# A decoder layer on eight cores: the late weight, rhs and context preparation moved into the attention slots

### What does this kernel compute?

```python
# 1. differential attention: 16 maps of 32 dims, 8 heads of 64 dims, causal
q, k, v = x @ Wq.T, x @ Wk.T, x @ Wv.T
q, k = rotary(rmsnorm(q)), rotary(rmsnorm(k))
a = softmax(causal(q @ k.T / sqrt(32)))            # 16 maps
o = layernorm((a[map 0] - lam * a[map 1]) @ v) * (1 - LAMBDA_INIT)
x = x + o @ Wproj.T
# 2. cross attention with the context (1024 x 512), then up, relu, down (W1, W2: 512 x 512)
X = LN(Q + softmax(Q @ ctx.T / sqrt(512)) @ ctx)
x = x + LN(relu(X @ W1.T + b1) @ W2.T + b2 + X)
# 3. int8 product: rows of lhs and columns of rhs (512 x 512) scaled by their largest value
x = x + (round(lhs / ls) @ round(rhs / rs)) * ls * rs
```

### Which lines change?

- The six late halves leave steps 3 to 8 and are made in slots 14, 16, 48, 50, 54 and 56. Their matrices are loaded from slots 3, 18 and 51 on, so the products of tile 0 wait for them themselves.
- The rhs chain leaves steps 6 to 11 and is spread over slots 36 to 47; its TensorE part writes the bank of the products in place of bank 7.
- The context halves move from slots 3 to 33 (one tile every 4 slots) to slots 21 to 43 (one every 3).
- What these parts are staged in moves to the buffers of tile 2 (rhs) and tile 3 (context, late weights), whose first loads now wait for them.
- The scores of chunk 0 use four banks in place of two, their products with v come two slots behind in place of one, and the head chain of chunk 0 is a slot later. Slots 0 to 6 run with the last steps but one, in place of slots 0 to 3.

Context lines are cut:

```diff
--- before.py
+++ after.py
@@ -62,7 +62,8 @@
-HEAD_LAGS = ((0, 2, 4, 5, 6), (0, 1, 2, 2, 3))
+HEAD_LAGS = ((1, 3, 5, 6, 7), (1, 2, 3, 3, 4), (0, 1, 2, 2, 3))
+VALUE_LAGS = (2, 1)
@@ -76,8 +77,9 @@
 ATTEND_SLOTS = keys_before(PAIRS)
-CONTEXT_SLOTS = HEADS * CT
-CONTEXT_START = 2
+CONTEXT_START, CONTEXT_PACE = 20, 3
+LATE_LOADS, LATE_AT = {5: 3, 18: 4, 51: 5}, {14: 6, 16: 7, 48: 8, 50: 9, 54: 10, 56: 11}
+RHS_LOAD, RHS_AT = 10, 36
 RING = 3
@@ -195,7 +197,7 @@
         attend_sb = sb("attend_sb", [P, 8704])
-        nat = attend_sb[:, 0:4 * KC * C].rearrange("p (s a c) -> p s a c", s=4, a=KC)
+        nat = attend_sb[:, 0:3 * KC * C].rearrange("p (s a c) -> p s a c", s=3, a=KC)
         a = Arena(attend_sb)
@@ -219,8 +221,6 @@
-        a = Arena(o_all[:, :, :].rearrange("p a b -> p (a b)"))
-        rhs_turned, rhs_q16, rhs_diag = a.take([KC, C]), a.take([KC, C], F16), a.take([KC, P])
         rhs_top, rhs_col, rhs_inv = (sb(n, [P, KC]) for n in ("rhs_top", "rhs_col", "rhs_inv"))
@@ -246,6 +246,7 @@
+        SET_WORDS = 8 * C
         main, normed, resid, turned_sb, probs, probsT = ([] for _ in range(6))
@@ -257,8 +258,11 @@
-        c_sb = grouped(shared[:, 2 * TILES * C:2 * (TILES + 1) * C], 2)
-        k_sb = grouped(shared[:, 2 * (TILES + 1) * C:2 * (TILES + 2) * C], 2)
+        a = Arena(shared)
+        a.at = 2 * TILES * C + 2 * SET_WORDS
+        rhs_turned, rhs_q16, rhs_diag = a.take([KC, C]), a.take([KC, C], F16), a.take([KC, P])
+        a.at = 2 * TILES * C + 3 * SET_WORDS
+        c_sb, k_sb, nat_late = a.take([2, C]), a.take([2, C]), a.take([KC, C])
         small = sb("small", [P, SETS, 18])
@@ -294,8 +298,10 @@
+        UNITS = 2 * keys_before(HEADS)
+
         def s_ps(unit):
-            return bank[:, 4 + unit % 2]
+            return bank[:, 2 + unit % 4 if unit < UNITS else 4 + unit % 2]
@@ -358,7 +364,7 @@
         def nat_half(i, h):
-            return nat[:, i % 4, 2 * h:2 * h + 2]
+            return (nat[:, i] if i < 3 else nat_late)[:, 2 * h:2 * h + 2]
@@ -370,20 +376,14 @@
-            return {PROJECT_STEPS - 3: range(0, 2), PROJECT_STEPS - 2: range(2, 4),
-                    PROJECT_STEPS - 1: range(4, SLOTS)}.get(s, ())
-
-        RHS_OUT = TILES + 1
-        LATE, FIRST = 3, 2
+            return {PROJECT_STEPS - 3: range(0, 3), PROJECT_STEPS - 2: range(3, 7),
+                    PROJECT_STEPS - 1: range(7, SLOTS)}.get(s, ())
+
+        FIRST = 2
...
             return (2 * (s - CT), 2 * (s - CT) + 1) if CT <= s < TILES else ()
-
-        def late_halves(s):
-
-            return [m for m in (QKV + s - LATE,) if QKV <= m < len(halves)]
-
@@ -407,11 +407,11 @@
-            return [p for p in range(PAIRS) if keys_before(p + 1) + HEAD_LAGS[p >= HEADS - 1][step] == n]
+            return [p for p in range(PAIRS) if keys_before(p + 1) + HEAD_LAGS[(p >= HEADS - 1) + (p >= HEADS)][step] == n]
...
-            u_, r = divmod(n - lag - CONTEXT_START, CONTEXT_SLOTS // TILES)
+            u_, r = divmod(n - lag - CONTEXT_START, CONTEXT_PACE)
             return [u_] if r == 0 and 0 <= u_ < TILES else []
@@ -420,7 +420,7 @@
                 if i >= 4:
-                    sp.wait_ge(w_lo, 2 * (i - 4) + 2)
+                    sp.wait_ge(w_lo, 2 * i)
                 rows_ = weights[i].rearrange("(a p) c -> p a c", p=P)
@@ -441,14 +441,10 @@
                 load_x(t)
-            load_matrix(3)
             load_x(6)
-            load_matrix(4)
             load_x(7)
...
                 load_ctx(t)
-            load_matrix(5)
-            sp.dma_start(rhs_turned, rhs_t.rearrange("(a p) c -> p a c", p=P)).then_inc(rhs_loaded, 16)
             for i, row in enumerate((lq1, lk1, lq2, lk2)):
@@ -460,7 +456,7 @@
                 if p == 0:
-                    sp.wait_ge(w_lo, len(halves))
+                    sp.wait_ge(w_lo, QKV)
@@ -474,8 +470,6 @@
                 slot = u_ % 2
-                if u_ < 2:
-                    sp.wait_ge(ctx_max_ready, 1)
                 reached(sp, v_lo, u_ - 1)
@@ -485,7 +479,9 @@
                     sp.wait_ge(combined, PAIRS)
-                elif t == 0:
+                elif t == 2:
+                    sp.wait_ge(rhs_chain, 9)
+                elif t == 3:
                     sp.wait_ge(kT_lo, TILES)
@@ -503,9 +499,6 @@
                     load_qk(3)
-                if s == TILES + 1:
-                    for u_ in range(2):
-                        load_context(u_)
                 t = s - OUT
@@ -520,7 +513,17 @@
                     load_qk(p + 1)
-                for u_ in context_at(n, 4):
+                if n == min(LATE_LOADS):
+                    for i in range(2):
+                        sp.wait_ge(qk_stored[i], 16 * 4 * TILES // 4)
+                if n in LATE_LOADS:
+                    load_matrix(LATE_LOADS[n])
+                if n == RHS_LOAD:
+                    sp.dma_start(rhs_turned, rhs_t.rearrange("(a p) c -> p a c", p=P)).then_inc(rhs_loaded, 16)
+                if n == CONTEXT_START - 6:
+                    for u_ in range(2):
+                        load_context(u_)
+                for u_ in context_at(n, 3):
                     if u_ + 2 < TILES:
@@ -589,8 +592,8 @@
                 pe.wait_ge(rhs_chain, 6 + half_)
-                pe.wait_ge(gain_chain, 1)
-                dst = w_ps.bitcast(F16)
+                pe.wait_ge(prod_read[0], 1)
+                dst = prod_ps(0).bitcast(F16)
                 for a_ in range(2):
@@ -604,7 +607,7 @@
                     for r in range(P // VD):
-                        last = pe.matmul(w_ps[r * VD:(r + 1) * VD, c * P:(c + 1) * P], ones[:, :], rhs_diag[:, c],
+                        last = pe.matmul(prod_ps(0)[r * VD:(r + 1) * VD, c * P:(c + 1) * P], ones[:, :], rhs_diag[:, c],
                                          start=True, stop=True)
@@ -616,7 +619,7 @@
                     pe.wait_ge(v_copied, TILES)
-                reached(pe, expd, n - 1)
+                reached(pe, expd, n - 3 if n < UNITS else n - 1)
                 q0 = span(p, j)
@@ -633,7 +636,7 @@
                     if p == 1:
-                        pe.wait_ge(rhs_chain, 9)
+                        pe.wait_ge(gain_chain, 1)
                 q0 = span(p, j)
@@ -654,9 +657,10 @@
-                p, j = attend_at(n - 1)
-                if 0 <= n - 1 and p < PAIRS:
-                    multiply(p, j)
+                for c, lag in enumerate(VALUE_LAGS):
+                    p, j = attend_at(n - lag)
+                    if n >= lag and p < PAIRS and p // HEADS == c:
+                        multiply(p, j)
                 for p in ended(n, TURN_OUT):
@@ -672,6 +676,10 @@
                 reached(pe, prod_read[lane(t)], place(t, lag, PRODS))
+                if t == 0:
+                    pe.wait_ge(w_lo, {PROJ: 8, UP: 10, DOWN: 12}[lag])
+                if (t, lag) == (1, PROJ):
+                    pe.wait_ge(rhs_chain, 9)
                 for c in range(KC):
@@ -719,8 +727,6 @@
                     if n == at(t, ON):
-                        if t == 0:
-                            pe.wait_ge(kT_lo, TILES)
                         pe.wait_ge(heads_normed, HEADS * (t // CT + 1))
@@ -749,6 +755,10 @@
                         int8(t)
+                if n in (RHS_AT + 6, RHS_AT + 8):
+                    rhs_integers((n - RHS_AT - 6) // 2)
+                if n == RHS_AT + 10:
+                    rhs_scales()
@@ -774,10 +784,6 @@
                     turn_context_max()
-                if s in (RHS_OUT, RHS_OUT + 1):
-                    rhs_integers(s - RHS_OUT)
-                if s == RHS_OUT + 2:
-                    rhs_scales()
                 for n in slots_after(s):
@@ -892,6 +898,8 @@
                         hi_probs(t)
+                if n in LATE_AT:
+                    hi_half(LATE_AT[n])
@@ -912,13 +920,11 @@
                     hi_qk(s - OUT, 0)
-                for m in late_halves(s):
-                    hi_half(m)
                 if 2 <= s < TILES:
...
                     hi_qk(s - OUT, 1)
-                if s == TILES + 1:
+                if s == TILES + RMS:
                     act.wait_ge(lam_chain, 4)
@@ -968,10 +974,10 @@
                 if k < 2:
-                    dve.tensor_copy(rhs_q[:, 2 * k:2 * k + 2], w_ps.bitcast(F16).rearrange("p (a b) -> p a b", a=2)
+                    dve.tensor_copy(rhs_q[:, 2 * k:2 * k + 2], prod_ps(0).bitcast(F16).rearrange("p (a b) -> p a b", a=2)
                                     ).then_inc(rhs_chain, 1)
                 else:
-                    dve.tensor_copy(rhs_scale[:, :], w_ps).then_inc(rhs_chain, 1)
+                    dve.tensor_copy(rhs_scale[:, :], prod_ps(0)).then_inc(rhs_chain, 1)
@@ -1205,7 +1211,7 @@
                     lo_values(u_)
-                for u_ in context_at(n, 3):
+                for u_ in context_at(n, 2):
                     lo_keys(u_)
@@ -1248,6 +1254,14 @@
                 attend(n)
+                if n in LATE_AT:
+                    lo_half(LATE_AT[n])
+                if n == RHS_AT:
```

(19 more changed lines are left out.)

### What does the profiler show before the change?

One profiled execution on the slowest core, in us unless ns is written; L12 is line 12 of the kernel. 1 busy time (PEld: TensorE's weight loads), 2 busy tenths in 40 slices (PEclk: granted clock), 3 DMA queues, 4 the chain that ended last, 5 costly groups with the idle time before them and its releaser, 6 DMA issues.

```text
span 493.3 us, 6180 instructions; the slowest of 8 cores (483.7 to 493.3 us)
## 1 busy us (share of the span) xinstructions
PE 428.2 (87%) x2113; PEld 191.0 (39%) x2113; DVE 303.7 (62%) x578; ACT 185.4 (38%) x362; POOL 146.0 (30%) x188
## 2 busy tenths in 40 slices
PE   1879998896999999998999899998966979999623
PEld 0334444352433333433344444433323545455210
DVE  3669889976467635153545836657454564565994
ACT  3354443255656556433423433624521232112000
POOL 2016445348266612021022022212202320130223
PEclk9987888886888889999899999999976999999875
DMA  7829533088696523213003003030003000000001
GB/s 210 275 61 263 131 91 106 0 178 207 143 194 178 134 61 83 56 32 86 0 1 64 1 24 63 1 86 0 23 1 106 1 0 1 1 1 0 1 21 64
DMA packets 34175, 36.39 MB, mean 74 GB/s; under 512 B 5472, under 2 KB 23904, under 8 KB 34144
## 3 DMA queue, kind: packets, MB, share of 16 engines
q1 hardware_dynamic: 34144, 36.00, 28.7%
HBM read 29.69 MB, written 6.29 MB: 73 GB/s over the span
## 4 chain that ended last, share of the span: by engine, by line
PE 55%; DVE 22%; issue 7%; ACT 6%; POOL 5%; DMA 3%; SPq 2%; POOLq 0%; ACTq 0%; DVEq 0%
PE bank L639 12%; PE bank L677 10%; PE bank L689 8%; PE bank L705 8%; PE bank L623 6%; PE bank L668 3%; ACT attend_sb L836 2%; DVE small L1135 2%; PE bank L646 2%; DMA attend_sb<-qk_scratch 2%; SPq L471 2%; POOL shared L1342 1%; POOL shared L1349 1%; PE bank L696 1%; PE bank L625 1%
## 5 line engine op out<-in xcount | busy, mean ns | idle before, releaser
L836 ACT ACTIVATE attend_sb<-bank 128x512 f32<-128x512 f32 (+1 forms) x192 | 84.1, 491 | 123.2 <-PE bank L625 73.1
L639 PE MATMUL bank<-attend_sb,v_all 128*64 128x512 f32 (+3 forms) x384 | 89.7, 549 | 0.0
L623 PE MATMUL bank<-attend_sb 128*128 128x512 f16 (+1 forms) x192 | 56.4, 349 | 6.1 <-DMA attend_sb<-qk_scratch 5.0
L553 PE MATMUL bank<-shared 128*128 128x512 f16 x192 | 53.5, 446 | 3.0 <-DVE shared L996 3.0
L1364 POOL TENSOR_TENSOR small<-small,eps 128x1 f32<-128x1 f32 x32 | 6.6, 207 | 136.1 <-DVE small L1137 136.1
L623 PEld LDWEIGHTS bank<-attend_sb 128*128 128x128 f16 x192 | 18.5, 100 | 47.3 <-ACT attend_sb L836 31.4
L1354 POOL TENSOR_TENSOR head_fac<-head_var,half 128x4 f32<-128x4 f32 x16 | 16.7, 1042 | 63.2 <-DVE head_var L1095 62.2
L553 PEld LDWEIGHTS bank<-shared 128*128 128x128 f16 x192 | 21.1, 111 | 31.9 <-issue 25.3
L689 PE MATMUL bank<-shared 128*128 128x512 f16 x144 | 32.1, 379 | 0.2 <-DVE shared L1129 0.2
L705 PE MATMUL bank<-shared 128*128 128x512 f16 x144 | 32.1, 379 | 0.0
L1129 DVE TENSOR_TENSOR shared<-bank,shared 128x512 f16<-128x512 f32 x18 | 12.3, 683 | 29.7 <-ACT shared L860 29.7
(11 more groups left out here) (179 smaller groups left out, 731.3 us busy)
## 6 DMA issues: line engine op xcount, KB each, us to landing
attend_sb<-qk_scratch SPq DMA_DIRECT2D x160, 64.0 KB, 2.4
shared<-in_ctx SPq DMA_DIRECT2D x16, 256.0 KB, 6.2
qk_scratch<-shared SPq DMA_DIRECT2D x16, 256.0 KB, 3.6
shared<-in_x SPq DMA_DIRECT2D x14, 256.0 KB, 3.7
attend_sb<-in_L_xattn_W_t SPq DMA_DIRECT2D x4, 512.0 KB, 7.3
shared<-in_ctx_t SPq DMA_DIRECT2D x8, 256.0 KB, 6.6
out<-shared SPq DMA_DIRECT2D x6, 256.0 KB, 2.1
attend_sb<-in_L_attn_Wq_t SPq DMA_DIRECT2D x2, 512.0 KB, 7.1
```

The lines of the kernel that those rows point to most:

```text
L553: last = pe.matmul(dst, xnT[:, slot, a_, c], w_qkv[n][:, b_, c], start=(c == 0 and (a_, b_) == (0, 0)), stop=(c == KC - 1 and a_ == 1))
L623: last = pe.matmul(s_ps(n)[:, q0:CHUNK], key, qk[:, 0, m, q0:CHUNK], start=True, stop=not diagonal(p, j))
L639: last = pe.matmul(o_ps(p)[m * VD:(m + 1) * VD, q0:CHUNK], v_all[:, j, h * VD:(h + 1) * VD], probs_of(p, j, m), start=(j == 0), stop=(j == ...
L836: act.activation(probs_of(p, j, m), s_ps(n)[:, span(p, j):CHUNK], ACT.Exp, scale=MAP_SCALE).then_inc(expd, 1)
```

### How long did it take before?

| | |
|---|---|
| time, median of 3 runs | 500.75 us (497.64 to 501.65) |
| the profiled execution: its own time | 495.12 us |
| its span on the slowest core (core 2) | 493.3 us |
| spans of the eight cores | 483.7 to 493.3 us |
| granted TensorE clock, mean of a core | 0.893 (cores 2 and 3) to 0.943 (core 6) |
| PE busy / DVE busy / ACT busy / POOL busy, core 2 | 428.2 / 303.7 / 185.4 / 146.0 us |

### Did it help?

Change in run time: +3.3%.

The changed kernel takes 513.29 us (median of 6 runs, 510.31 to 514.5) against 499.2 us (median of 6, 495.77 to 501.65) of the kernel before on the same chip: a ratio of 1.0333, 95% interval 1.0286 to 1.038. It is slower.

The account below looks back on a forecast made before the run. VectorE was taken to bound the projection stage and TensorE chunk 1. The terms -14 (first score), -1 (chunk 0), +2.7 (rhs work), +3 (hold-ups) and +1 (low-clock cores) sum to -8.3 us: 492.5 us, range 485 to 499.

Parts of the forecast that it names:

- The first score comes about 14 us earlier.: Projection stage: without late halves and rhs chain, three long steps save 11 us and the short steps 3 us.
- Chunk 0 should be a little denser, 1 us.: Chunk 0: four score banks and a lag of two were to gain 1 us.
- 2.7 us of rhs turns and broadcasts on TensorE.: Chunk 1, bound by TensorE: rhs broadcasts (1.3 us) and turns (about as much) among its matmuls cost 2.7 us.
- Operations of 3 us in single slots hold up TensorE: 3 us.: Chunk 1: VectorE has room, but its moved operations delay turned halves that TensorE waits for, costing an estimated 3 us.
- the gain is some 5 us smaller: Cores 2 and 3, projection stage: lower-clocked TensorE is nearly full already, so 1 us is taken off the gain.
- The rival: Slots 36 to 56: moved work stalls TensorE over 1 us eleven times; projection gains only 5 us; 504 us; slower 0.09.

### Why was the prediction wrong?

The forecast was 492.5 us (485 to 499), faster; the kernel takes 513.3 us, 3.3% slower than before. The step that failed is the one that gave the rhs chain room: with VectorE busy 47 of 90 us in chunk 1, the moved work was to cost 2.7 us of TensorE's work and 3 us of hold-ups. Slots 32 to 48 grew by some 22 us instead, the larger part of it waits of TensorE. The main cause is the rhs chain (VectorE's and GpSimd's preparation of the int8 operand) in slots 36 to 47, in the way of the first output projection: with it alone put back, the span of a typical core falls from 508.7 to 492.6 us, 13.2 us of that in slots 38 to 48, and the ratio to before from 1.033 to 1.013. Second comes chunk 0 (slots 0 to 31), where the moved loads made TensorE wait for its q and k. Point by point, with a typical core for both kernels (span 485.2 before, 508.7 after, +23.5 us):

- **"The first score comes about 14 us earlier." Right way, size off: 8.3 us.** VectorE was the bound and was relieved (34.3 to 23.6 us busy of 35). But the late halves were priced at the 2.8 to 3.0 us that the trace of before shows, and they take 1.22 us where GpSimd is quiet; the rest was waiting beside GpSimd's rotary products, which stayed. A VectorE that arrives earlier met a context load that had not landed: 5.33 us on the slowest core. And TensorE waits longer for q and k ahead of the first score, 5.4 us in place of 4.5.
- **"Chunk 0 should be a little denser, 1 us." Wrong sign: 8.8 us longer.** The prediction looked at TensorE's busy share there and not at the DMA engines, busy 0.8 of the time in before. The late weights and rhs brought three megabytes of loads into this stage, and 8.0 of the 8.8 us are waits of TensorE ahead of its scores, 5.4 to 8.2 us of them for the one load of q and k at slot 16. With the late halves alone moved, the start came 5.1 us earlier and chunk 0 grew by 8.9 us; with the load of Wproj issued behind that of q and k, most of the wait moved from the fifth head to the sixth. Over eight kernels, each megabyte above before goes with 2.5 to 4.8 us.
- **"2.7 us of rhs turns and broadcasts on TensorE." Right: 2.8 us.**
- **"Operations of 3 us in single slots hold up TensorE: 3 us." This is the step that failed.** Slots 38 to 48 grow by 17.8 us: 12.2 us of new waits (12.4 of TensorE's time idle against 0.2), 2.8 us of rhs work, and the remaining 2.8 us or so are matmuls that run slower behind the waits: 12 of them took 5.30 us at a granted clock of 0.50 after 8.07 us idle, against 2.76 us before. Slots 32 to 38 add 4.5 us (2 us when taken core by core). The prediction took VectorE's mean share (47 of 90 us) as room. What counts is what stands ahead of one low half in the order of VectorE: 8.4 us of rhs work, and context halves that wait for GpSimd, which itself waits for rhs values from VectorE. Moved alone the rhs chain cost 7.3 us in these slots; with the context halves there as well 13.2 us. Moving the rhs integers behind the low half took the wait ahead of the product from 6.9 to 4.0 us and cut slots 38 to 48 by 2.6 us; the trace shows the chain over GpSimd in what remained. Taking the context halves out of these slots cut them by 7.9 us.
- **On cores with a lower clock "the gain is some 5 us smaller", 1 us in the sum. Too large, and without effect on the time.** No core of the changed kernel had the lower clock in the executions of the comparison. In a later run, the changed kernel with only the load of Wproj issued later, two cores had it (0.88), and their first score came at 104.5 and 105.7 us, against 114.9 and 112.4 on the two such cores of before: 8.6 us earlier on average, where the cores with the higher clock gained 10.2.
- **The rival named the slots, and not the operations.** It foresaw some 11 us of stalls and 504 us in all. The stalls came (12.2 us), but it put moved halves and rhs work on one footing in slots 36 to 56. Slots 48 to 95, with four late halves in them, are 0.9 us longer (1.4 us with the late halves moved alone): ScalarE makes the high half and VectorE the low one, with no third engine between them. Its 5 us for the projection at a low clock was not needed; chunk 0 was not in it.

What stays open: the four score banks and the lag of two were never tried apart. Slots 0 to 12 are 2.9 us shorter with them (17.7 against 20.6), but other slots also moved into the last steps there. Of the 13.2 us of the rhs chain, the shares of VectorE's order and of the meeting with the context halves are not separated. Whether chunk 0 suffers from the rate of the DMA engines itself, or from the small q and k transfers standing behind the large ones, isn't settled either; GpSimd and VectorE waiting for context loads are part of it.

### What carries over to other kernels?

An engine's mean busy share is no room: before work is moved into a stage, look at what stands in the order of that engine just ahead of the operation that the bounding engine waits for, and whether the moved work has a step on a second engine that is itself waiting. Count the bytes of the stage that receives the loads, and look at which load stands behind them: with the DMA engines 80% busy, three further megabytes cost what the relief of VectorE had gained (8.8 against 8.3 us). In this kernel a chain with several hand-overs between engines was dear to move (13.2 us in ten slots), and single operations with their data at hand were cheap (four late halves, about 1 us).

### What did the runs show of the hardware?

A VectorE operation of 1.22 us took up to 3.30 us in before when GpSimd worked on SBUF at the same time. The timeline of before, core 2, at one of these meetings:

```profile
70.26 2.40 DVE L932 SCALAR_TENSOR_TENSOR w_up<-attend_sb,w_up 128x1024 f16<-128x1024 f32 x1
```

```profile
69.23 2.35 POOL L1342 TENSOR_TENSOR shared<-shared 128x1024 f32<-128x1024 f32 x1 [2.20 <-DVE shared L1009]
```

GpSimd's ends at 71.58; 1.23 us more is 72.81, and VectorE's ended at 72.66. For all six late halves on this core the same sum comes out within 0.16 us. The Trainium skill, SBUF — State Buffer, SBUF: two separate sides, says that the two engines share a pair of ports, held by one of them for a whole instruction. These rows agree. It is why a duration taken from a crowded stage overstates the work that leaves it.

After waits of 3.2 to 8.1 us, on the cores with the higher clock, the 12 matmuls of the product took 4.1 to 5.3 us in place of 2.8, at a granted clock of 0.67 to 0.50. The longer wait does not mean the slower product: after 8.07 us they took 5.30 us on core 5 of the changed kernel and 4.13 on core 7, and with the context halves put back 5.30 us after only 4.86.
